# Attention fused with a feed-forward block on eight cores: where the filler blocks, the row sums and the values products stand inside a window of eight score steps

### What is the reference?

```python
def layer(x):                                    # x: (2, 4096, 2048) float32
    h = layernorm(x)
    q, k, v = h @ wq, h @ wk, h @ wv              # 32 query heads, 8 key/value heads of 64
    q, k = rope(q), rope(k)
    scores = einsum('bqgrd,bkgd->bgrqk', q, k) / sqrt(64)
    attn = softmax(scores)                        # over all 4096 keys
    o = einsum('bgrqk,bkgd->bqgrd', attn, v)
    x = x + layernorm(o @ wo)
    h = layernorm(x)
    hid = relu(h @ sign(up_weight).T * up_scale)  # 8192 hidden units
    return x + layernorm(hid @ sign(down_weight).T * down_scale * output_scale)
```

### What was edited?

The two filler halves now stand behind the first two pairs of a window, and the values of the first four steps behind the third. Behind the fourth, the row sums of all eight steps come first and the values of the last four steps after them. Since the values are now the last readers of the `ex` tiles, all waits on the count of row sums (`sm`) outside VectorE become waits on the count of values blocks (`pv`, two in a window). No instruction on a tile is added or left out.

```diff
@@ sync_prog, dn_load, gpsimd_prog: the same replacement in three places
-            e.wait_ge(S["sm"], 4 * 32)
+            e.wait_ge(S["pv"], 8 * 32)
...
@@ -572,15 +572,15 @@
                 if m < STEPS:
                     e.wait_ge(S["ex"], m - 2)
                     score(m)
-            if j % 2 == 0:
-                behind(w, j // 2)
+            if j < 2:
+                behind(w, j)
             else:
-                e.wait_ge(S["ex"], 2 * p + 2)
-                values(2 * p - 2)
-            if j == 3:
-                if not ROOM[w]:
-                    e.wait_ge(S["smev"], w)
-                sums(w)
+                e.wait_ge(S["ex"], 8 * w + 4 * j - 4)
+                if j == 3:
+                    if not ROOM[w]:
+                        e.wait_ge(S["smev"], w)
+                    sums(w)
+                values(8 * w + 4 * j - 8)
         for c in range(REST, FIRST_TB):
             for k in range(16):
                 fill(c, k)
@@ -674,7 +674,7 @@
         for n in range(STEPS):
             e.wait_ge(S["sc"], n + 1)
             if n >= RING:
-                e.wait_ge(S["sm"], (n - RING) // 8 + 1)
+                e.wait_ge(S["pv"], 2 * ((n - RING) // 8 + 1))
             e.activation(ex[n % RING][:], P[:, (n % 3) * 1024:(n % 3 + 1) * 1024], AF.Exp,
                          bias=-20.0, scale=0.125).then_inc(S["ex"], 1)
             for tl in range(4):
@@ -686,7 +686,7 @@
             if i < 4:
                 if i == 0:
                     e.wait_ge(S["xn2"], 4)
-                    e.wait_ge(S["sm"], WINDOWS)
+                    e.wait_ge(S["pv"], 8 * 32)
                 else:
                     e.wait_ge(S["xr2"], 4 + i)
                 e.dma_start(out=xa[2][:], in_=x[(4 + i) * 128:(5 + i) * 128, :]).then_inc(S["xaB"], 16)
```

More of the change, by code:

```diff
@@ L254, in sync_prog @@
                     if tl < 2:
-                        e.wait_ge(S["sm"], 4 * 20)
+                        e.wait_ge(S["pv"], 8 * 20)
                     else:
```

### What does the profiler show before the change?

How to read it: one execution, slowest core, us unless ns; L and a number is a source line. 1 busy time by engine, 2 the same in 40 slices (tenths; PEclk the granted TensorE clock), 3 DMA queues, 4 the chain that set the end, 5 groups by cost and what they waited for, 6 DMA issues and landing times.

```text
span 2349.1 us, 37205 instructions; the slowest of 8 cores (2334.8 to 2349.1 us)
## 1 busy us (share of the span) xinstructions
PE 2101.5 (89%) x13440; PEld 897.4 (38%) x13440; DVE 1097.5 (47%) x1551; ACT 1128.7 (48%) x1265; POOL 121.8 (5%) x199
## 2 busy tenths in 40 slices
PE   4768899999888887995899999999999999999998
PEld 3545334343332332332333333344444444444443
DVE  3657465656675665556555555532510132320113
ACT  5655577777776777775788878700000000000000
POOL 0000000000000000003000000000000000000000
PEclk9979999999999999997999999999999999999999
DMA  9995777875999776656555555463622233332231
GB/s 253 257 272 174 136 131 152 171 145 89 220 222 143 127 126 117 126 109 202 132 112 112 112 108 109 99 166 82 187 99 72 99 117 116 101 132 99 81 108 72
DMA packets 78368, 322.29 MB, mean 137 GB/s; under 512 B 9072, under 2 KB 9072, under 8 KB 65392
## 3 DMA queue, kind: packets, MB, share of 16 engines
q0 software_dynamic: 27504, 120.63, 32.0%
q1 hardware_dynamic: 47232, 174.12, 22.6%
q10 hardware_dynamic: 3456, 25.17, 3.0%
HBM read 359.76 MB, written 65.01 MB: 181 GB/s over the span
## 4 chain that ended last, share of the span: by engine, by line
PE 74%; DVE 12%; DMA 7%; issue 6%; ACT 1%; DVEq 0%; POOL 0%; SPq 0%; ACTq 0%; POOLq 0%
PE P L492 19%; PE P L615 16%; PE P L524 8%; PE P L509 8%; PE P L466 5%; DMA xb<-x 4%; PE P L475 4%; PE P L534 4%; DVE sms L834 3%; PE P L454 3%; PE P L446 3%; PE P L595 2%; DVE rt L738 2%; DVE rt L737 1%; DVE rt L740 1%
## 5 line engine op out<-in xcount | busy, mean ns | idle before, releaser
L678 ACT ACTIVATE ex<-P 128x1024 bf16<-128x1024 f32 x1024 | 978.8, 1025 | 313.6 <-PE P L509 304.0
L492 PE MATMUL P<-xn2T,upb 128*128 128x512 bf16 x2048 | 456.5, 379 | 31.6 <-DVE sms L834 22.6
L632 ACT ACTIVATE agg<-agg,epsb 128x1 f32<-128x1 f32 x24 | 7.1, 294 | 814.9 <-DVE agg L911 629.5
L492 PEld LDWEIGHTS P<-xn2T,upb 128*128 128x128 fp8e4 x2048 | 193.6, 98 | 283.6 <-issue 62.2
L524 PE MATMUL P<-ex,VT 128*64 128x512 bf16 x2048 | 272.9, 388 | 0.0
L615 PE MATMUL P<-dnb,hid_a 128*128 128x512 fp8e4 x896 | 195.0, 379 | 2.9 <-DVE y L812 1.7
L861 DVE TENSOR_SCALAR f0o<-f0i 128x2048 fp8e4<-128x2048 bf16 x128 | 157.1, 1227 | 22.7 <-DVE f0i L857 22.5
L509 PE MATMUL P<-QA,KT 64*128 64x512 bf16 x1024 | 159.7, 384 | 7.4 <-ACT ex L678 3.9
L509 PE MATMUL P<-QB,KT 64*128 64x512 bf16 x1024 | 161.4, 388 | 4.5 <-ACT ex L678 3.9
L904 DVE TENSOR_TENSOR yd<-P,dnsb 128x512 f32<-128x512 f32 x32 | 21.8, 680 | 298.1 <-PE P L615 267.6
L524 PEld LDWEIGHTS P<-ex,VT 128*64 128x64 bf16 x2048 | 94.7, 110 | 162.8 <-issue 111.2
(11 more groups left out here) (106 smaller groups left out, 1966.4 us busy)
## 6 DMA issues: line engine op xcount, KB each, us to landing
xb<-x SPq DMA_DIRECT2D x32, 1024.0 KB, 11.8
f0i<-upw POOLq DMA_DIRECT2D x64, 512.0 KB, 7.5
f0i<-dnw POOLq DMA_DIRECT2D x64, 512.0 KB, 5.7
upb<-scr_up SPq DMA_DIRECT2D x64, 512.0 KB, 4.5
dnb<-scr_dn SPq DMA_DIRECT2D x56, 512.0 KB, 3.9
R<-xnsp SPq DMA_DIRECT2D x10, 2048.0 KB, 11.4
wq<-wq POOLq DMA_DIRECT2D x32, 512.0 KB, 7.1
scr_up<-f0o SPq DMA_DIRECT2D x64, 256.0 KB, 3.3
```

Source lines behind the costliest of these rows:

```text
L492: m = e.matmul(dst, upb[L % 4][:, (b % 2) * 2048 + k * 128:(b % 2) * 2048 + (k + 1) * 128], xn2T[:, k * 512:(k + 1) * 512], start=(k == 0) ...
L678: e.activation(ex[n % RING][:], P[:, (n % 3) * 1024:(n % 3 + 1) * 1024], AF.Exp, bias=-20.0, scale=0.125).then_inc(S["ex"], 1)
```

### How long did it take before?

| what | value |
|---|---|
| time, median of 3 runs | 2349.66 us (2345.43 to 2350.69) |
| the profiled execution | 2350.47 us, span 2349.1 us |
| busy share PE / DVE / ACT / POOL | 89% / 47% / 48% / 5% |
| exponentials on ScalarE | first starts at 249.9 us, last at 1529.0 us, 1024 of 1025 ns on average, 978.8 us busy |
| idle of ScalarE before them | 313.6 us, 304.0 us of it until PE L509 (scores) |
| PE busy, 100 us from 1230 us | 93.17 us, granted clock 1.00 |
| PE busy, 100 us from 730 us | 83.06 us, granted clock 0.97 |
| chain that ended last | PE 74%, DVE 12%, DMA 7%, issue 6% |

### Did it help?

Change in run time: -2.9%.

| | before | after |
|---|---|---|
| time, median | 2349.66 us | 2280.95 us |
| ratio, 95% interval | | 0.9708 (0.9684 to 0.9732) |
| granted TensorE clock, die medians | 0.980, 0.981 | 0.977, 0.976 |
| core 0: first to last start of an exponential | 249.9 to 1529.0 us | 248.0 to 1448.7 us |
| core 0: span | 2349.1 us | 2270.6 us |

The kernel is 68.7 us faster by the medians. Of the three runs after the change one, 2513.42 us, had die 0 at a granted clock of 0.86 and is left out of the ratio; the others took 2280.95 and 2278.03 us. The page after is that of core 4, now the slowest; its rows are the span, the busy shares, the chain by engine, and the exponentials.

What follows compares the result with a forecast made beforehand. The prediction took TensorE as the limit in the attention steps, stopped once a window by the filler's wait for the row sums. Sum: 67 + 6 - 8 - 6, about 59 us faster, so 2291 us, range 2272 to 2318.

Steps and rivals of the forecast that it cites:

- TensorE's order, not ScalarE, sets the pace: Attention steps: TensorE is the limit; windows near 800 us take about 9.9 us against ScalarE's some 8.2 us.
- ScalarE's need: Attention steps: ScalarE needs 1.025 us a step, some 8.2 us a window.
- two filler halves in a row: Start of a window: ScalarE gets pairs about 2.4 us apart, enough to keep TensorE free of waits for it.
- an even feed of ScalarE: Rival for the filler halves moved alone: two filler blocks in a row pay, 2285 us, nearly all the gain; no chance given.
- The ordinary windows: Three windows of four: the filler's wait goes, about 90 times some 0.75 us, 67 us; the sums' evacuation wait, 6.5 us, too.
- The reason given for the sums' wait: Between chunk and sums: a values block and a pair of scores, the same as before in another order; 6.5 us goes.
- The window after a unit's end: Every fourth window: VectorE copies values, 0.69 us, ahead of the sums; wait about 1.3 us, some 8 us lost over 30.
- The 6 us held back: Near 740 us: some 6 us more may stay lost where a weight load, not TensorE, sets the pace.
- The slower side: VectorE late in every window, a 1.3 us wait in all 128, not 0.8: plus 64 us, 2414 us; slower 0.05.

### Why was the prediction right?

**The main cause.** In a window of eight score steps TensorE writes the row sums and a filler chunk (16 matmuls of another projection) into one PSUM bank by turns, and each handover of it goes through VectorE, which has to read the one out before the other may start. In the kernel before, TensorE stood still before the filler of nearly every window, and also before the sums where the chunk takes VectorE long: in a query window of 9.92 us on core 0, 0.88 us before the filler and 0.28 us before the sums. The change puts other work of TensorE into both gaps, and the same kind of window takes 8.76 us, without either wait. Neither half of the change does that alone: with only the sums moved ahead of the last values the kernel took 2373.86 us (24.7 slower), with only the filler halves moved to the front it took 2325.59 us (23.5 faster), with both 2280.95 us (68.7 faster than 2349.66).

TensorE's timelines show in which windows the time went. In the table a window runs from its first row-sum matmul to that of the next window and is named by the filler in it; each entry is the time of all such windows of a core, in us, as the mean of the eight cores.

| windows | before | only filler halves moved | only sums moved | both | both, and VectorE's sums before its copy |
|---|---|---|---|---|---|
| 32 ordinary, up-projection chunk | 304.9 | 302.6 | 299.1 | 280.3 | 280.2 |
| 59 ordinary, another chunk | 600.8 | 583.0 | 596.3 | 542.0 | 543.7 |
| 29 first after a unit's end | 286.9 | 276.7 | 322.2 | 294.5 | 258.4 |
| 4 with transposes | 48.1 | 53.9 | 47.1 | 52.0 | 51.7 |
| 3 without filler | 23.0 | 23.5 | 23.0 | 23.8 | 24.2 |

In the 91 ordinary windows the halves of the change alone gave 20.1 and 10.4 us, and both together 83.4 us. Moving the sums up hides the filler's wait but opens the sums' own wait, 1.19 us in a query window, unless the filler has ended earlier. In the 29 windows after a unit's end (a unit is a pair of heads by a half of the rows, four windows) the sums moved alone cost 35.3 us, more than the whole loss of that kernel: there VectorE copies the unit's values before it takes the sums, so the filler's wait stays and the sums' wait is added.

**What bounds the steps.** That TensorE's order, not ScalarE, sets the pace held. ScalarE's need, put at eight times 1.025 us or 8.2 us a window, was read too high. On core 0 of the kernel before, eight exponentials in a row, with nothing to wait for between them, took 7.44 us, so the next one starts before the recorded end of the last:

```profile
880.86 7.44 ACT L678 ACTIVATE ex<-P 128x1024 bf16<-128x1024 f32 x8 [0.84 <-PE P L509]
```

The sum of the prediction did not use the 8.2 us. That two filler halves in a row keep TensorE free of waits for ScalarE held too: its scores waited 7.7 us for exponentials before and 6.8 us after, on core 0. That an even feed of ScalarE pays by itself is refuted: with the filler halves moved alone, the 32 up-projection windows, where the sums had not waited for an evacuation, became 2.4 us shorter together.

**The ordinary windows, put at 67 us for the filler's wait (90 times 0.75) and 6.5 us for the sums' wait.** Held in kind, and too small: 83.4 us. The 32 up-projection windows gave 24.6 us, 0.77 each, as forecast; the other 59 gave 58.8 us, 1.00 each. What was mis-sized is what the chunk's evacuation cost. The list of waits counted only 0.21 us of a 0.28 us delay of the sums in a query window, as the modelled end of a matmul lies about 0.07 us behind the issue of the next. It also left out that the rotary work (the steps on VectorE that take a query or key chunk out of the bank), not yet done when the sums were ready, pushed back their addition, by 0.13 us in that window. The chain of waits of the kernel before shows such a window: from the rotary steps through the sums to the next filler.

```profile
717.22 0.63 DVE rt L737
...
719.47 0.36 DVE KT L743
720.08 0.69 DVE sms L834
720.77 0.46 issue
721.23 1.89 PE P L466 x8
```

How the 1.00 us splits among the kinds of chunk, no run isolated. The reason given for the sums' wait was off as well: between chunk and sums there stands not the same work in another order but one pair of scores more, 2.06 us of TensorE's work where there were 1.52.

**The window after a unit's end, put at a wait of 1.3 us and 8 us lost over 30 windows.** Held: 1.29 us on core 0, and 7.6 us lost over 29 windows. Two effects are in it. With the filler halves moved alone these windows became 10.2 us shorter, as the rotary work no longer stood ahead of copy and sums; with the sums put first as well they became 17.8 us longer. That last wait was not needed: with VectorE taking the sums before the copy the kernel took 2245.65 us, 35.3 us less than the change, and these windows 36.1 us less.

**Not foreseen.** The four pairs of transposes (L482), which stand in the same bank, now have only a pair of scores between their two halves: their wait for VectorE grew from 1.7 to 10.2 us on core 0, while the wait for the sums before them fell from 13.7 to 7.5 us. Their windows became 3.9 us longer. The 6 us held back for a late weight load near 740 us cannot be told apart: the wait listed for it is 5.9 us before and 5.1 us after, but no run isolated it.

**The size.** The time of 2291 us came out 10 us too long, about what the ordinary windows gave beyond forecast. That the 6 us held back and the 4 us lost at the transposes are near each other is luck; they have nothing to do with one another.

**The slower side.** The prediction's way to a slower time was a VectorE that is late in every window, so that the filler waits 1.3 us in each. It did not come about. With the sums moved alone VectorE was late in another way, for the sums after rotary chunks (1.19 us), and that kernel was slower, though by the windows after a unit's end.

**Gaps that repeat, and a queue in order.** The Trainium skill, "Perfetto Trace Analysis", section Optimization Strategy, says that the same gap repeating on the engine that should be saturated can mean that SBUF or PSUM has too little room for the next tile. The trace agrees: 0.82 us before the filler in ordinary query windows, with two users of one bank. The page speaks of buffer counts and tile sizes; here the room stayed the same and the order in which the two users come was changed. The Trainium skill, "PSUM — Partial Sum Buffer", section Engine vs sequencer instructions, says that VectorE's queue is strictly first in, first out. The trace of the changed kernel agrees: the sums' matmuls were all issued by 807.32 us, but VectorE added them only at 809.16 us, behind the copy, and exchanging the two gave 35.3 us.

### What carries over to other kernels?

Where two streams of work take turns on one PSUM bank through another engine, look at both handovers and at what the matrix engine can do in each: moving a block out of one gap into the other only moves the wait. Put the producer of the evacuated data as early and the next user as late as the independent work allows, and size the cover against the evacuation's whole path, from the last matmul's issue to the next start. Then look at the evacuating engine's own order: an operation that waits for something later must not stand ahead of the one that frees the bank. And compare the windows kind by kind: one number for the kernel hid that the sums moved alone helped most windows a little and hurt 29 of them more.

### What did the runs show that was not expected?

- The list of waits understates what a wait costs, by about 0.07 us each: a 0.82 us idle before the filler was 0.88 us from start to start (1.42 us after the scores instead of 0.54). Over the 91 ordinary windows that is, by estimate, 6 us for one handover in each.
- Where a matmul's record is missing, the wait before it changes size and name. In the changed kernel the same wait reads 1.29 us, released by VectorE's sums, on core 0, and 1.51 us, released by an exponential, on core 4, whose filler shows seven matmuls instead of eight. The run with VectorE's order exchanged decided for the sums.
